# Head projections: values copied a quarter late by ScalarE, a pair of maxima between the low parts, the last quarter normalised by GpSimd

## What was changed

ScalarE copies the values of all quarters, each after the high parts of the next quarter. VectorE makes the first low part, then the first pair of maxima that is due, then the second low part; TensorE makes that pair's scores right after the products of the quarter. GpSimd normalises the last quarter of each batch in two steps, a scaling by tile and a maximum with zero. In batch 0 ScalarE copies the first transposed quarter right after normalising it. The transposes of a batch's first quarter are issued ahead of the values of the quarter before.

```diff
@@ store (SyncE)
-                sp.wait_ge(v_kept[n % 2], n // 2 + 1)
+                sp.wait_ge(v_kept, n + 1)
@@ GpSimd
+            def norm_last(b):
+                k, r = b % RING, b % 2
+                quarter = x[k][:, T - RT:T, :]
+                pool.wait_ge(chain, (b + 1) * CHAIN)
+                for t in range(T - RT, T):
+                    ins = nc.gpsimd.tensor_scalar(x[k][:, t, :], x[k][:, t, :], rstd[r][:, t:t + 1], shift[r][:, t:t + 1], ALU.mult, ALU.add)
+                ins.then_inc(last_scaled, 1)
+                pool.wait_ge(last_scaled, b + 1)
+                nc.gpsimd.tensor_scalar(quarter, quarter, 0.0, None, ALU.max).then_inc(last_normed, 1)
+
+            root(0)
+            norm_last(0)
+            for b in range(1, B):
+                root(b)
+                norm_last(b)
@@ split (VectorE)
-                for a in range(2):
+                for a in parts:
...
-                if n % 2 == 1:
-                    dve.wait_ge(v_done, n + 1)
-                    for g in range(2):
-                        ins = nc.vector.tensor_copy(v[:, k, g, :, :, 0:HD],
-                                                    v_ps[:].rearrange("p (t g a d) -> p g t a d", g=2, a=2, d=HD)[:, g])
-                    ins.then_inc(v_kept[1], 1)
@@ VectorE
-                    split(b, q)
+                    split(b, q, (0,))
+                    for i in due(b, q)[:1]:
+                        take(i)
+                    split(b, q, (1,))
                     if q == 0 and 1 <= b < B - 1:
                         stats(b + 1)
-                    for i in due(b, q):
+                    for i in due(b, q)[1:]:
                         take(i)
@@ ScalarE
-            for q in range(CH):
-                norm(0, q)
+            norm(0, 0)
             keep_hT(0, 0)
+            norm(0, 1)
+            norm(0, 2)
             for b in range(B):
                 for q in range(CH):
                     high(b, q)
+                    if q > 0:
+                        keep_v(b, q - 1)
+                    elif b > 0:
+                        keep_v(b - 1, CH - 1)
                     if q + 1 < CH:
                         keep_hT(b, q + 1)
                     elif b + 1 < B:
                         keep_hT(b + 1, 0)
-                    keep_v(b, q)
-                    if q < 2 and b > 0:
-                        norm(b, q + 2)
+                    if q == 0 and b > 0:
+                        norm(b, 2)
                     elif q >= 2 and b + 1 < B:
                         norm(b + 1, q - 2)
+            keep_v(B - 1, CH - 1)
@@ TensorE
                     products(b, q)
+                    for i in due(b, q)[:1]:
+                        score(i)
                     if q + 1 < CH:
                         turn_nodes(b, q + 1)
-                    for i in due(b, q):
-                        score(i)
-                        break
+                    elif b + 1 < B:
+                        turn_nodes(b + 1, 0)
                     values(b, q)
-                    if q + 1 == CH and b + 1 < B:
-                        turn_nodes(b + 1, 0)
                     for i in due(b, q)[1:]:
                         score(i)
```

More of the change, by code:

```diff
@@ L1103, in nodes1_and_first_maxima @@
         qk_done, hi_done, lo_done, v_done = s.sem("qk_done"), s.sem("hi_done"), s.sem("lo_done"), s.sem("v_done")
-        v_kept = [s.sem(f"v_kept{g}") for g in range(2)]
+        v_kept = s.sem("v_kept")
         stored = [s.sem(f"stored{k}") for k in range(RING)]
+        last_scaled, last_normed = s.sem("last_scaled"), s.sem("last_normed")
         mx_scored, mx_taken = s.sem("mx_scored"), s.sem("mx_taken")
@@ L1171, in _, with root @@
             pool.wait_ge(consts_ready, 6)
-            for b in range(B):
+            def root(b):
                 if b > 1:
-                    pool.wait_ge(normed, CH * (b - 1))
+                    pool.wait_ge(normed, (CH - 1) * (b - 1))
+                    pool.wait_ge(last_normed, b - 1)
                 norm_root(nc, pool, tmp, minus_half[:], rstd[b % 2][:], chain, b * CHAIN + NORM_STEPS, rooted)
+            def norm_last(b):
[12 more added lines that the diff above has]
+                norm_last(b)
         @block.vector
@@ L1188, in shifts, with split @@
                 if b > 1:
-                    dve.wait_ge(normed, CH * (b - 1))
+                    dve.wait_ge(normed, (CH - 1) * (b - 1))
+                    dve.wait_ge(last_normed, b - 1)
                 norm_shift(nc, dve, tmp, rstd[b % 2][:], shift[b % 2][:], chain, rooted, b + 1)
-            def split(b, q):
+            def split(b, q, parts):
                 n, k = CH * b + q, q % RING
@@ L1272, in keep_v @@
                 n, k = CH * b + q, q % RING
[L1273 to L1278, removed]
+                act.wait_ge(v_done, n + 1)
+                if b > 0:
+                    act.wait_ge(stored[k], 16 * PARTS * b)
+                for g in range(2):
+                    ins = nc.scalar.copy(v[:, k, g, :, :, 0:HD],
+                                         v_ps[:].rearrange("p (t g a d) -> p g t a d", g=2, a=2, d=HD)[:, g])
+                ins.then_inc(v_kept, 1)
             act.wait_ge(consts_ready, 2)
-            for q in range(CH):
-                norm(0, q)
+            norm(0, 0)
             keep_hT(0, 0)
+            norm(0, 1)
+            norm(0, 2)
             for b in range(B):
@@ L1300, in turn_nodes @@
                 n = CH * b + q
-                pe.wait_ge(normed, n + 1)
+                if q < CH - 1:
+                    pe.wait_ge(normed, (CH - 1) * b + q + 1)
+                else:
+                    pe.wait_ge(last_normed, b + 1)
                 if n >= 2:
@@ L1319, in values @@
                 if n >= 1:
-                    pe.wait_ge(v_kept[(n - 1) % 2], (n - 1) // 2 + 1)
+                    pe.wait_ge(v_kept, n)
                 for t in range(4):
```

## The program it belongs to

```python
# x: (8, 2048, 128); adj: (2048, 2048); four heads of 32 columns
h = jnp.maximum(_layernorm(x), 0.0)
q = (h @ W_q).reshape(8, 2048, 4, 32).transpose(0, 2, 1, 3)
k = (h @ W_k).reshape(8, 2048, 4, 32).transpose(0, 2, 1, 3)
v = (h @ W_v).reshape(8, 2048, 4, 32).transpose(0, 2, 1, 3)
scores = jnp.einsum('bhnd,bhmd->bhnm', q, k) / np.sqrt(32)
scores = jnp.where(adj == 0, -jnp.inf, scores)
attn = softmax(scores)
x = x + (attn @ v, heads side by side) @ W_o + b_o
```

## Where the time went without the edit

| | |
|---|---|
| time, median of 3 runs (range) | 3625.47 us (3624.1 to 3626.09) |
| profiled execution: its own time / span | 3624.69 / 3622.9 us |
| busy in the span: PE / DVE / ACT / POOL | 3428.6 / 3094.3 / 1725.3 / 1796.2 us |
| 690 to 715 us: PE / DVE / ACT / POOL busy, granted clock, DMA share | 18.65 / 19.87 / 12.31 / 2.90 us, 0.80, 0.99 |
| 740 to 765 us: the same | 19.57 / 18.96 / 12.75 / 2.90 us, 0.81, 0.50 |
| 765 to 790 us: the same | 20.05 / 21.73 / 18.71 / 2.90 us, 1.00, 0.66 |

### Its profile

The page is one execution under the profiler, slowest core; times in us unless marked ns, Lnnn a source line. Parts: engine busy times, 40 slices in busy tenths (PEclk is TensorE's granted clock), DMA queues, the critical chain, the costliest instruction groups (busy, mean ns, idle before and its releaser), DMA issues. The chain is left out here.

```text
span 3622.9 us, 57768 instructions
## 1 busy us (share of the span) xinstructions
PE 3428.6 (95%) x21151; PEld 1800.0 (50%) x21151; DVE 3094.3 (85%) x7048; ACT 1725.3 (48%) x3565; POOL 1796.2 (50%) x873
## 2 busy tenths in 40 slices
PE   6799997779999999999999999999988999699999
PEld 5699997441111111111111111111116999699999
DVE  8799997579999999999999999999956776477777
ACT  7522230655666666666666666666652554300110
POOL 6300001107888888888888888888880111000000
PEclk9999998899999999999999999999998999899999
DMA  8612121860110011101110111001003332211220
GB/s 316 227 54 89 54 88 73 260 208 4 29 29 18 16 29 30 29 6 29 29 29 6 29 29 29 13 22 29 6 11 107 111 117 83 118 48 62 85 88 24
DMA packets 80380, 240.88 MB, mean 66 GB/s; under 512 B 13664, under 2 KB 40928, under 8 KB 65888
## 3 DMA queue, kind: packets, MB, share of 16 engines
q1 hardware_dynamic: 79376, 236.85, 19.3%
q10 hardware_dynamic: 720, 0.33, 0.0%
HBM read 152.00 MB, written 85.13 MB: 65 GB/s over the span
## 5 line engine op out<-in xcount | busy, mean ns | idle before, releaser
L1603 POOL TENSOR_TENSOR a_w<-a_w,keep_mask_t 128x1024 f32<-128x1024 f32 x768 | 1626.0, 2145 | 300.8 <-ACT a_w L1588 300.8
L1588 ACT ACTIVATE a_w<-a_sc_ps 128x512 f32<-128x512 f32 x2048 | 1111.6, 594 | 718.4 <-PE a_sc_ps L1510 716.7
L1543 DVE CUSTOM_DVE_ANT_0 a_mx_ps<-a_mx_ps,a_mbias 128x512 f32<-128x512 f32 x1992 | 1310.7, 718 | 74.1 <-PE a_mx_ps L1472 73.2
L1488 PE MATMUL a_o_ps<-a_w,a_v 128*33 128x512 f32 x4096 | 1080.8, 606 | 5.9 <-POOL a_w L1603 5.8
L991 PE MATMUL g_acc<-g_hv,g_w 128*128 128x129 f32 x8192 | 920.9, 276 | 26.8 <-ACT g_hv L947 26.8
L991 PEld LDWEIGHTS g_acc<-g_hv,g_w 128*128 128x128 f32 x8192 | 920.2, 193 | 27.3 <-ACT g_hv L947 27.2
L1510 PE MATMUL a_sc_ps<-a_qs,a_ks 97*128 97x512 f16 x2048 | 622.2, 385 | 0.4
L920 DVE SCALAR_TENSOR_TENSOR g_w<-g_row,keep_s,keep_mask_t 128x1024 f32<-128x1024 f32 x384 | 484.9, 1282 | 123.6 <-PE g_acc L991 116.3
L1556 DVE TENSOR_TENSOR a_w<-a_w,keep_mask_t 128x1024 f32<-128x1024 f32 x256 | 456.0, 1781 | 37.3 <-ACT a_w L1588 31.8
L1472 PEld LDWEIGHTS a_mx_ps<-a_ks,a_qs 32*128 32x128 f16 x1992 | 88.8, 91 | 789.1 <-DVE a_mx L1543 428.0
L1472 PE MATMUL a_mx_ps<-a_ks,a_qs 32*128 32x512 f16 x1992 | 376.5, 385 | 7.5 <-DVEq L1560 7.5
(11 more groups left out here) (273 smaller groups left out, 2202.9 us busy)
## 6 DMA issues: line engine op xcount, KB each, us to landing
p_adj_in<-in_adj SPq DMA_DIRECT2D x16, 1024.0 KB, 8.8
g_row<-u_rows SPq DMA_DIRECT2D x24, 512.0 KB, 7.7
v<-p_v SPq DMA_DIRECT2D x32, 264.0 KB, 3.6
a_v<-v SPq DMA_DIRECT2D x16, 528.0 KB, 3.6
h_nodes<-p_h SPq DMA_DIRECT2D x8, 1032.0 KB, 3.9
g_h<-h_nodes SPq DMA_DIRECT2D x8, 1032.0 KB, 7.6
p_x<-in_x SPq DMA_DIRECT2D x8, 1024.0 KB, 7.4
mask_bias<-p_mbias SPq DMA_DIRECT2D x16, 512.0 KB, 9.5
```

The costliest lines, as they stand in the source:

```text
L1488: mm = nc.tensor.matmul(o_ps[2 * HD * a:2 * HD * a + HD + 1, c % 2, :], v[u][:, jt, a, :], w[:, g % PB, a, :], start=(jt == 0), stop=(jt = ...
L1543: last = nc.vector.tensor_tensor_reduce(out=mx_ps[:, buf, a, :], in0=mx_ps[:, buf, a, :], in1=mbias[:, t, kc * BANK:(kc + 1) * BANK], scal ...
L1588: nc.scalar.activation(w[:, g % PB, a], sc_ps[:, n % SB], ACT.Exp, scale=SCALE).then_inc(exp_done, 1)
L1603: nc.gpsimd.tensor_tensor(w[:, g % PB], w[:, g % PB], keep["mask_t"][:, jt, c * BANK:(c + 1) * BANK].unsqueeze(1).to_broadcast([P, 2, BANK ...
```

## On the chip

Run time stayed within half a per cent, down by 0.46%.

The changed kernel took 3607.68 us (median of 5 runs, 3606.93 to 3609.92) against 3624.12 us (3623.45 to 3626.09) beside it: 16.4 us less, ratio 0.9954, 95% interval 0.9940 to 0.9969. The profiled execution took 3607.2 us, its span is 3605.3 us.

The account below looks back on a forecast made before the run. The prediction took VectorE to pace the projection stage, some 170 of 3625 us, with no engine full. Its terms, -12 - 4 - 4 + 5 = -15 us, were kept as 13 because first batches await transfers: 3612 us, range 3598 to 3625.

Parts of the forecast that it names:

- VectorE sets the pace of the later batches: Projection stage: VectorE's low parts, then maxima releasing TensorE's next scores, set 22.65 us a batch, 5.7 us a quarter.
- The pair fills VectorE's wait for the second high part, about 0.9 us, and lets the second score start earlier, 12 us in 18 quarters: Projection stage, VectorE: maxima between the low parts save perhaps 0.7 us in each of 18 quarters, 12 us.
- The value copies off VectorE give another 4 us: Later batches: 7 to 8 us of copies leave VectorE, partly in idle time, so 4 us is gained.
- The late copy on ScalarE costs 5 us in the early quarters: ScalarE-paced early quarters: value copies ahead of transposed nodes add about 0.5 us each, 5 us over ten.
- The earlier start gives up to 4 us: Stage start: ScalarE turns to the first quarter after 4 tiles instead of 16, up to 4 us if transfers allow.
- GpSimd's part fits: GpSimd's last quarter, four scalings of 0.533 us and a maximum, fits in a batch with room to spare.
- The way in which it would have gone wrong: Late value copy delays stores and first head loads 4 us, TensorE waits on earlier scores: 3632 us; slower: 0.10.

Follow-up runs that it names:

- The pair alone: Kernel before, with only the first pair of maxima between VectorE's low parts and its scores right behind TensorE's products: 3608.44 us, ratio 0.9955.
- the late values alone: Kernel before, with only ScalarE copying all values behind the next quarter's high parts and first-quarter transposes ahead of values: 3617.33 us, ratio 0.9981.

## Afterwards

### Why the prediction was right, and where a step was wrong

The forecast was 3612 us, faster by about 13; measured were 3607.68 us, faster by 16.4 and inside the range. The main cause: in a quarter with two pairs of maxima TensorE's next products stand behind the second pair's scores, and these wait until VectorE has taken the first pair. The change lets VectorE take it ahead of the second low part. With this order on VectorE alone in the kernel before it took 3610.49 us (14.0 us gained), with TensorE's first score moved up as well 3608.44 us (15.4 us). The order is the largest part alone, but not the only way to that gain: taken out of the changed kernel it cost 5.0 us (3612.67), as the value copies taken off VectorE shorten the same wait.

- **VectorE sets the pace of the later batches: right.** TensorE's wait for the maxima between 690 and 805 us fell from 22.7 to 4.6 us, and batch 5 from 22.65 to 18.86 us.
- **The pair fills VectorE's wait for the second high part, about 0.9 us, and lets the second score start earlier, 12 us in 18 quarters: wrong in its first half, right in its second, and too small.** In the later batches of the kernel before, that wait stood only in four quarters with TensorE at half clock, 0.89 us in three and 0.51 in one; in the others the two low parts stood back to back or 0.05 us apart (1.28 to 1.43 us for both, 0.69 each). What gained is the earlier release: the second low part, and in every other quarter the value copies of 0.74 us, went behind the first pair. Only 14 of the 18 quarters have two pairs. The pair alone gave 15.4 us. In batches 6 and 7, with TensorE's query products at full clock, quarters with two pairs went from 5.97 to 5.05 us by it, and to 4.63 with the whole change. The sum also left out the clock: before, three quarters between 703 and 787 us ran their query products at half clock, in 2.08 instead of 1.02 to 1.13 us, and took 6.99, 7.29 and 7.00 us, by an estimate against those 5.97 us some 3.4 us too long together. A fourth, begun at 694.33 us, took 7.76 us, and 4.67 in the changed kernel. Between 703 and 787 us the granted clock is 0.90 before and 1.00 after. It fell behind waits, so it is read here as a result of the same cause; no run changes the one without the other.
- **The value copies off VectorE give another 4 us: wrong, that was the step that failed.** Two things were missed. The gain was added to the pair's, but both shorten the same stretch of VectorE: the fourteen quarters with maxima in batches 3 to 7 became 16.1 us shorter in sum by the pair alone, 14.8 by the late values alone, and 20.8 by the whole change. And the late copy's cost was put on the early quarters alone: the first quarters of batches 3 to 7, which carry no maxima, grew from 15.8 to 21.0 us in sum wherever the values were late. Alone in the kernel before, the late values gave 7.1 us; with the pair in place they gained nothing: the changed kernel with the old value copies took 3604.00 us, less than the 3607.68 with the late ones. (The forecast counted 7 to 8 us of VectorE's copies in the later batches; 12 of the 16 quarters that it copied lie there, 9 of its 12.0 us.)
- **The late copy on ScalarE costs 5 us in the early quarters: right in size, by another mechanism.** From the first products of batch 0 to those of batch 2 it took 33.96 us instead of 29.83, 4.1 more, and 29.37 with the value copies put back. The forecast had ScalarE's longer queue for it. The trace shows a loop of 4.10 us a quarter through ScalarE's copy, the next values and the next products; the quarter from 645.09 us took 4.10 us too, though ScalarE stood idle for 1.62 us ahead of its high parts.
- **The earlier start gives up to 4 us: right, and eaten at once.** The first products began at 635.75 instead of 639.49 us, but batch 2 began at 669.71 against 669.32: the 3.7 us went into the late copy. With the value copies put back it began at 665.37.
- **GpSimd's part fits: right.** A scaling took 0.448 us and the maximum 1.492, against 0.533 us for a scaling in an earlier stage. With ScalarE normalising again the changed kernel took 3609.97 us, whose runs overlap with 3606.93 to 3609.92, so no gain of this part is shown.
- **The way in which it would have gone wrong** (stores held back, scores waited for earlier, 3632 us) did not happen: the second quarter of batch 2, which waits for the first loads of heads, was followed by products at 684.79 us where it was 684.43.

That the sum came so near is in part luck: the pair gave 3.4 us more than its 12, and the late copies, put down as 1 us of net cost, cost 3.7. Between batch 2 and the last quarter 134.89 us became 115.88, and with the pair alone 116.48: the rest of the change moves time about, and adds little.

### What to carry to other kernels

When engines hand work to each other in order, look for the instruction whose result releases the longest queue, and put it ahead of work that nobody waits for yet; here one pair of maxima ahead of one low part was worth 14 us with no work removed. Gains of two parts that shorten the same stretch need not add up (16.1 and 14.8 us made 20.8 here), so each is to be tried alone and on top of the other. A copy moved to another engine, behind the next step's work, frees the engine that made it, but with a single buffer it closes a loop, and every step shorter than that loop grows: here quarters of 3.15 us became 4.2.

### What the runs showed of the hardware

- The same two waits of TensorE had different ends in the kernel before: 0.68 and 1.21 us ahead of scores at 736.54 and 739.22 were followed by products of 2.08 us, while 0.68 and 1.20 us at 780.19 and 782.87 were followed by products of 1.13 us. A longer one, 2.16 us at 798.87, was followed by 1.13 us too. What tells them apart stays open.
- With the same matmuls, TensorE's granted clock between 703 and 787 us was 0.90 before, 0.96 with VectorE's order alone changed, 0.98 with the first score moved up as well, and 1.00 with the whole change.
